# First layer norm moved tile by tile into the node weights, and a later place for the norm in the third graph product

## The diff under test

`TileNorm` holds the norm of one tile, which `MixNorm` had. `node_weights` now calls it for tile t-1 in the pairs of tile t, scales and splits the rows there (`scale_rows` on ScalarE, `split_rows` on GpSimd), and `layernorm("1")` is gone. The bias is added by GpSimd pair by pair instead of by one VectorE addition over all of `res`; the weights are rounded by VectorE instead of ScalarE; the tiles' features are copied into `node_a` by DMA instead of ScalarE, with one `node_a` for both turns; the loops over tiles are unrolled. In `MixNorm` the norm of tile t-1 stands in the late part of tile t, ahead of the wait for tile t's residual.

```diff
+        class TileNorm:
+
+
+            def __init__(self, ctx, tag, past, square=None):
+                self.past = past
+                self.square = sb(f"square{tag}", [P, 2, B, C], ctx=ctx) if square is None else square
+                self.slots = 2 if square is None else 1
+                self.stat = sb(f"stat{tag}", [P, T, 5, B], ctx=ctx)
+                (self.total_ok, self.mean_ok, self.centred, self.squared, self.var_ok, self.rooted, self.rstd_ok,
...
+            def centre(self, v, t):
+                total, mean = self.stat[:, t, 0], self.stat[:, t, 1]
+                nc.vector.tensor_reduce(total, res[:, t], AX.X, ALU.add).then_inc(self.total_ok, 1)
+                v.wait_ge(self.total_ok, self.past + t + 1)
+                nc.vector.tensor_scalar(mean, total, 1.0 / C, None, ALU.mult).then_inc(self.mean_ok, 1)
+                v.wait_ge(self.mean_ok, self.past + t + 1)
+                nc.vector.tensor_tensor(act[:, t], res[:, t], mean.unsqueeze(2).to_broadcast([P, B, C]),
+                                        ALU.subtract).then_inc(self.centred, 1)
+
+            def variance(self, v, t):
+                v.wait_ge(self.squared, self.past + t + 1)
+                nc.vector.tensor_reduce(self.stat[:, t, 2], self.square[:, t % self.slots], AX.X, ALU.add)\
+                    .then_inc(self.var_ok, 1)
+
+            def scale(self, v, t):
+                rstd = self.stat[:, t, 4]
+                v.wait_ge(self.rooted, self.past + t + 1)
+                nc.vector.reciprocal(rstd, self.stat[:, t, 3]).then_inc(self.rstd_ok, 1)
+                v.wait_ge(self.rstd_ok, self.past + t + 1)
+                nc.vector.scalar_tensor_tensor(out=act[:, t], in0=act[:, t], scalar=0.0,
+                                               in1=rstd.unsqueeze(2).to_broadcast([P, B, C]), op0=ALU.max,
+                                               op1=ALU.mult).then_inc(self.act_ok, 1)
...
+            def squares(self, a, t):
+                a.wait_ge(self.centred, self.past + t + 1)
+                if t >= self.slots:
+                    a.wait_ge(self.var_ok, self.past + t + 1 - self.slots)
+                nc.scalar.activation(self.square[:, t % self.slots], act[:, t], ACT.Square).then_inc(self.squared, 1)
+
+            def root(self, a, t):
+                a.wait_ge(self.var_ok, self.past + t + 1)
+                nc.scalar.activation(self.stat[:, t, 3], self.stat[:, t, 2], ACT.Sqrt, scale=1.0 / C,
+                                     bias=tiny[:, 0:1]).then_inc(self.rooted, 1)
...
             def vector_late(self, v, t, u):
+                if t >= 1:
+                    v.wait_ge(self.mix_used, t + 1)
+                    self.norm.centre(v, t - 1)
+                if t >= 2:
+                    self.norm.variance(v, t - 2)
+                if t >= 3:
+                    self.norm.scale(v, t - 3)
                 Mix.vector_late(self, v, t, u)
-                self.centre(v, t)
-                if t >= 1:
-                    self.variance(v, t - 1)
-                if t >= 2:
-                    self.scale(v, t - 2)
 
             def vector_last(self, v):
-                self.scale(v, T - 2)
-                self.variance(v, T - 1)
-                self.scale(v, T - 1)
-                v.wait_ge(self.act_ok, T)
-
-            def normalise(self, a, t):
-                a.wait_ge(self.centred, t + 1)
-                if t >= 2:
-                    a.wait_ge(self.var_ok, t - 1)
-                nc.scalar.activation(self.square[:, t % 2], act[:, t], ACT.Square).then_inc(self.squared, 1)
-
-            def root(self, a, t):
-                a.wait_ge(self.var_ok, t + 1)
-                nc.scalar.activation(self.stat[:, t, 3], self.stat[:, t, 2], ACT.Sqrt, scale=1.0 / C,
-                                     bias=tiny[:, 0:1]).then_inc(self.rooted, 1)
+                v.wait_ge(self.mix_used, T + 1)
+                self.norm.centre(v, T - 1)
+                self.norm.variance(v, T - 2)
+                self.norm.scale(v, T - 3)
+                self.norm.variance(v, T - 1)
+                self.norm.scale(v, T - 2)
+                self.norm.scale(v, T - 1)
+                v.wait_ge(self.norm.act_ok, self.norm.past + T)
...
             def scalar_late(self, a, t, u):
                 Mix.scalar_late(self, a, t, u)
                 if t >= 1:
-                    self.normalise(a, t - 1)
+                    self.norm.squares(a, t - 1)
                 if t >= 2:
-                    self.root(a, t - 2)
+                    self.norm.root(a, t - 2)
 
             def scalar_last(self, a):
-                self.root(a, T - 2)
-                self.normalise(a, T - 1)
-                self.root(a, T - 1)
+                self.norm.squares(a, T - 1)
+                self.norm.root(a, T - 2)
+                self.norm.root(a, T - 1)
...
-        def node_weights(y1, y2):
+        def node_weights(y1, y2, high, low):
...
+                    for t in range(1, T):
+                        sp.wait_ge(turned_ok, 4 * t)
+                        sp.dma_start(node_a[:, :, 0, :], act[:, t]).then_inc(moved, 16)
+                        sp.dma_start(node_a[:, :, 1, :], y1[:, t]).then_inc(moved, 16)
+                        sp.wait_ge(turned_ok, 4 * t + 2)
+                        for k in range(2):
+                            sp.dma_start(node_a[:, :, k, :], y2[:, t]).then_inc(moved_b, 16)
...
+                    def scale_rows(t):
+                        a.wait_ge(norm.act_ok, norm.past + t + 1)
+                        nc.scalar.activation(y1[:, t], act[:, t], ACT.Copy, scale=dinv[:, t:t + 1]).then_inc(y_ok, 1)
+                        a.wait_ge(y_ok, t + 1)
+                        nc.scalar.activation(high[:, t], y1[:, t], ACT.Copy).then_inc(y_high, 1)
+
+                    nc.scalar.activation(node_a[:, :, 0, :], act[:, 0], ACT.Copy)
+                    nc.scalar.activation(node_a[:, :, 1, :], y1[:, 0], ACT.Copy).then_inc(staged, 1)
+                    a.wait_ge(turned_ok, 2)
+                    for k in range(2):
+                        ins = nc.scalar.activation(node_a[:, :, k, :], y2[:, 0], ACT.Copy)
+                    ins.then_inc(staged, 1)
+                    stage_emb(0)
                     for which in range(2):
-                        split_high(0, 0, which)
-                    stage(1)
-                    a.wait_ge(w_in, 48)
-                    for k in range(2):
-                        nc.scalar.activation(w_high[:, k], w_rows[:, k], ACT.Copy).then_inc(w_high_ok, 1)
-                    with a.Fori(0, T // 2) as i:
-                        for u in range(2):
-                            t = 2 * i + u
-                            for unit in range(UNITS):
-                                scale_late(t, u, unit)
-                                if unit == 0:
-                                    wait_apart(a, prod_used, UNITS * t + 2)
-                                    wait_apart(a, scaled_ok, UNITS * t + 2)
-                                    stage_emb((t + 1) % T, 1 - u)
-                                if unit in (2, 4):
-                                    split_high(t + 1, 1 - u, unit // 2 - 1)
-                                if unit == 5:
-                                    stage((t + 2) % T)
+                        split_high(0, which)
+                    nc.scalar.activation(std[:], deg[:], ACT.Sqrt, bias=ones[:, 0:1]).then_inc(std_ok, 1)
+                    a.wait_ge(bias_ps, 1)
+                    nc.scalar.activation(bias, prod[1][:, 0].rearrange("p (t o) -> p t o", t=T), ACT.Copy)\
+                        .then_inc(bias_ok, 1)
+                    a.wait_ge(dinv_ok, 1)
...
+                            if unit == 1 and t >= 2:
+                                scale_rows(t - 2)
+                            if unit in (2, 4) and t < T - 1:
+                                split_high(t + 1, unit // 2 - 1)
+                            if unit == 3 and t >= 1:
+                                norm.squares(a, t - 1)
+                            if unit == 6 and t >= 1:
+                                norm.root(a, t - 1)
+                    norm.squares(a, T - 1)
+                    scale_rows(T - 2)
+                    norm.root(a, T - 1)
+                    scale_rows(T - 1)
...
+                            if t < T - 1:
                                 if unit == 1:
-                                    pe.wait_ge(staged, t + 2)
-                                    turn(node_a, turned_a)
+                                    pe.wait_ge(moved, 32 * (t + 1))
+                                    pe.wait_ge(high_ok, 4 * t + 2)
+                                    turn(turned_a)
                                 if unit == 3:
-                                    turn(node_b, turned_b)
+                                    pe.wait_ge(moved_b, 32 * (t + 1))
+                                    turn(turned_b)
...
+                    def split_rows(t):
```

(178 more changed lines are left out.)

155 lines of the change are left out of this document (30 added, 125 removed).

## What the kernel has to compute

```python
h = jnp.maximum(_layernorm(x, axis=-1), 0.0)
x = x + _L0_gnn_ref(h, adj, embedding, weight, bias)
# L0: A_stack = [I, A, 2 A A - I]; w = einsum('nd,dkio->nkio', embedding, weight)
#     x_g = einsum('knm,bmc->bnkc', A_stack, h)
#     out = einsum('bnki,nkio->bno', x_g, w) + einsum('nd,do->no', embedding, bias)
h = jnp.maximum(_layernorm(x, axis=-1), 0.0)
x = x + _L1_gnn_ref(h, adj, W)
# L1: A_td = A + eye(N); dinv = rsqrt(A_td.sum(1))
#     H = einsum('bmd,nm->bnd', h, dinv * A_td * dinv); out = H @ W.T
h = jnp.maximum(_layernorm(x, axis=-1), 0.0)
...
```

## Baseline

| what | value |
|---|---|
| median of three runs | 2659.04 us |
| profiled execution, its own time | 2660.74 us |
| its span | 2658.9 us |
| TensorE busy, whole span | 2441.4 us (92%) |
| VectorE, ScalarE, GpSimd busy, whole span | 2196.5, 1886.6, 601.3 us |
| node weights: first product of the loop | 170.79 us |
| 201 to 345 us: TensorE, VectorE, ScalarE, GpSimd busy | 138.76, 78.34, 89.65, 92.90 us |
| last product of the node weights | 339.48 us |
| layer norm alone | 345 to 375 us |
| third graph product, first turn to last residual | 376 to 459 us |
| one tile's norm, in the third product | VectorE 0.69 + 0.17 + 0.69 (centre), ScalarE 0.62 (square), VectorE 0.68 (variance), ScalarE 0.29 (root), VectorE 0.19 + 0.69 (scale) |
| one pair's tree on GpSimd | 1.30 + 0.74 + 0.46 + 0.46 + 0.45 us |
| loads of the weights, 1.05 MB in pieces of 256 bytes | DMA engines at work about 152.2 to 158 us |

### Profiler output for the unedited kernel

How to read it: one execution, slowest core, us unless ns; L and a number is a source line. 1 busy time by engine, 2 the same in 40 slices (tenths; PEclk the granted TensorE clock), 3 DMA queues, 4 the chain that set the end, 5 groups by cost and what they waited for, 6 DMA issues and landing times. The chain is left out here.

```text
span 2658.9 us, 47264 instructions
## 1 busy us (share of the span) xinstructions
PE 2441.4 (92%) x14481; PEld 1484.1 (56%) x14481; DVE 2196.5 (83%) x3307; ACT 1886.6 (71%) x3509; POOL 601.3 (23%) x637
## 2 busy tenths in 40 slices
PE   4989947799999999999999999999999997999499
PEld 4779945455555455555545555545555553555277
DVE  5245565899999999999989999999999995999622
ACT  4346652688787788888778878877787875888443
POOL 1026620311121212121121211111121212344300
PEclk9989978899999999999999999999999998999799
DMA  4000000001111110101001011100010101000001
GB/s 114 0 17 0 0 4 28 17 16 21 21 20 21 22 21 18 24 17 24 17 22 20 17 25 17 24 18 21 20 21 21 20 21 44 1 0 0 0 0 32
DMA packets 64899, 51.17 MB, mean 19 GB/s; under 512 B 44488, under 2 KB 46032, under 8 KB 64592
## 3 DMA queue, kind: packets, MB, share of 16 engines
q1 hardware_dynamic: 64720, 48.99, 8.4%
HBM read 44.51 MB, written 4.46 MB: 18 GB/s over the span
## 5 line engine op out<-in xcount | busy, mean ns | idle before, releaser
L1108 ACT ACTIVATE scoreh<-scoreh,lowh 128x1024 f32<-128x1024 f32 x513 | 590.9, 1152 | 235.8 <-DVE lowh L1095 213.5
L1085 DVE TENSOR_TENSOR scoreh<-s_psh,adjs 128x1024 f32<-128x1024 f32 x514 | 624.6, 1215 | 50.4 <-PE s_psh L1055 36.7
L1095 DVE CUSTOM_DVE_ANT_0 scoreh<-scoreh,zeroh 128x1024 f32<-128x1024 f32 x513 | 654.6, 1276 | 0.0
L1065 PE MATMUL turnedh<-ident,scoreh 128*128 128x128 f32 x4096 | 564.9, 281 | 19.5 <-ACT prob_th L1118 13.8
L1118 ACT ACTIVATE prob_th<-turnedh 128x512 f32<-128x512 f32 x1024 | 550.8, 591 | 21.4 <-PE turnedh L1065 19.5
L1065 PEld LDWEIGHTS turnedh<-ident,scoreh 128*128 128x128 f32 x4096 | 439.7, 141 | 214.2 <-issue 136.5
L1075 PE MATMUL o_psh<-prob_th,valuesh 128*64 128x512 f32 x2064 | 499.5, 605 | 0.0
L1354 POOL TENSOR_TENSOR cat<-cat,positive 128x512 f32<-128x512 f32 x130 | 166.4, 1280 | 1010.4 <-ACT positive L1307 1010.4
L1090 DVE TENSOR_SCALAR zeroh<-scoreh 128x1024 f32<-128x1024 f32 x514 | 366.5, 713 | 0.1
L1055 PE MATMUL s_psh<-v_hh,xx_hh 64*128 64x512 f32 x1030 | 260.0, 501 | 11.9 <-issue 8.8
L1055 PEld LDWEIGHTS s_psh<-v_hh,xx_hh 64*128 64x128 f32 x1030 | 96.7, 184 | 303.6 <-issue 192.2
(11 more groups left out here) (229 smaller groups left out, 3905.9 us busy)
## 6 DMA issues: line engine op xcount, KB each, us to landing
rinv_rows<-rinv_line SPq DMA_DIRECT2D x129, 256.0 KB, 4.0
adjs<-in_adj SPq DMA_DIRECT2D x8, 512.0 KB, 7.2
rinv_line<-rinvh SPq DMA_DIRECT2D x129, 2.0 KB, 1.4
res<-in_x SPq DMA_DIRECT2D x8, 256.0 KB, 5.0
res_kept<-res SPq DMA_DIRECT2D x8, 256.0 KB, 2.0
res_again<-res_kept SPq DMA_DIRECT2D x1, 2048.0 KB, 7.9
out<-res_again SPq DMA_DIRECT2D x8, 256.0 KB, 2.6
w_heads<-in_L_gnn_Wh SPq DMA_DIRECT2D x2, 256.0 KB
```

The costliest lines, as they stand in the source:

```text
L1065: ins = nc.tensor.transpose(self.turned[k][:, m * P:(m + 1) * P], self.score[:, j % 4, c:c + P], ident[:])
L1085: nc.vector.tensor_tensor(self.score[:, j % 4, :], self.s_ps[j % 2][:], adjs[:, j, :], ALU.mult)\
L1095: nc.vector.tensor_tensor_reduce(self.score[:, j % 4, :], self.score[:, j % 4, :], self.zero[:, j % 2, :], 1.0, 3.0e38, ALU.add, ALU.min, ...
L1108: nc.scalar.activation(self.score[:, j % 4, :], self.score[:, j % 4, :], ACT.Exp, scale=-1.0, bias=self.low[:, slot, j:j + 1], accum_out=s ...
```

## A guess before measuring

TensorE was taken to bound the node weights, busy 138.76 of 144 us, then idle for 36.26. The terms 22 + 3 + 1.9 + 10 - 2.5 gave 34 us saved: 2625 us, between 2614 and 2639.

## On the chip

Faster: a run takes 1.5% less time than it did.

The changed kernel takes 2618.63 us, the median of four runs (2616.86 to 2624.53), against 2659.2 us (2658.44 to 2660.34): a ratio of 0.9851, 95% interval 0.9834 to 0.9868. That is 40.6 us less; 34 had been forecast.

The account below looks back on a forecast made before the run.

Parts of the forecast that it names:

- The idle time behind the node weights: Behind the node weights: seven tiles' norms hidden in VectorE's and ScalarE's gaps, end at 352.5 instead of 374.6, 22 us saved.
- the chain behind the last tree: Behind the node weights' last pair: one tile's norm, copies and GpSimd's subtraction, 7.1 us with handovers, after the 0.45 add.
- The start: Start of node weights: 4.42 us bias addition goes, VectorE rounds the weights; 168 instead of 170.8, 3 us saved.
- The loop: Node weights' loop: sixteen transposes fewer save 1.9 us; 2.5 us charged for waits on y2's DMA copies and other frictions.
- The third product: Third graph product: TensorE's 11.9 us of waits for node shrink, the one of 5.0 keeping about 2; 10 us saved.
- The way to a slower kernel: Node weights' seven rows: late 256-byte copies or VectorE-GpSimd slowing cost over 5 us each, 2665 us; chance of slower 0.02.

## Looking back

### Why the prediction was right in its sign and range, and 6.4 us too high

The main cause of the 40.6 us: TensorE bounded this part of the kernel and stood idle for 36.3 us while the layer norm ran alone; with seven of eight tiles' norms in the gaps that VectorE, ScalarE and GpSimd have beneath the node weights' products, it is idle for 15.9 us. The second cause is the norm's later place in the third graph product, 82.1 to 68.3 us. Undone one at a time, each took about its share away: with the product's old order put back, the kernel took 2630.75 us, with the product's new order as the only change 2644.2, against 2659.6 of the kernel before beside it. With all else of the change kept but the norms gathered behind the loop, it took 2646.43 us, and TensorE was idle for 41.0.

- **The idle time behind the node weights: 22 us forecast, 20.3 measured, for the norms hidden beneath the products.** The mechanism was right; what the forecast missed is the chain behind the last tree, 7.1 us forecast, 8.7 measured (343.96 to 352.63). GpSimd subtracts another tile's low part in the same microseconds, and VectorE's small multiply takes 0.61 us instead of 0.17 beside it, the scale 1.43 instead of 0.69: together 1.2 of the 1.6 us. With the norms gathered behind the loop the scale takes 1.52 us where it starts within a GpSimd subtraction, and the subtraction 1.75 instead of 1.26 where a VectorE subtraction of two on-chip inputs had started 0.06 us ahead of it. The Trainium skill, page "SBUF — State Buffer", section "SBUF: two separate sides", says that GpSimd and VectorE, when its instruction has two inputs in the on-chip memory and GpSimd's reads it too, share a pair of ports, which the one that starts first holds to its end while the other is blocked. By that rule a scale that starts beside a subtraction ends late by what was left of it; the trace agrees (0.8 us late with 1.0 left in the gathered kernel, 0.7 late with 0.9 left in the changed one), and the one that was first was not lengthened.
- **The start: 3 us forecast, 2.75 measured.** VectorE's chain came as summed, from the weights' landing at 158.1 to the first product at 167.3. In the run with only the product changed, where this code is the old one, the same stretch took 19.1 us instead of 20.6, so up to 1.5 of the 2.75 may be scatter: the product of the bias ran at the low clock before (3.41 us) and not in that run (1.96).
- **The loop: 0.6 us of loss forecast (1.9 gained, 2.5 charged), 1.9 measured. Undersized.** Sixteen transposes went, yet the products took 170.57 us instead of 168.69, so 3.8 us were added. The copies of y2 by DMA made TensorE wait twice, 1.8 us in all, rather than seven times; one wait for VectorE took 0.6. At its start the clock stays at 1.2 GHz for 4.3 us of the products instead of 3.1 (granted clock 0.71 from 167 to 175 us against 0.57, less the idle part), about 0.6 us. Some 0.8 us I could not place.
- **The third product: 10 us forecast, 13.8 measured. This is the step that was mis-sized.** The prediction took the gain from the waits for `node` alone, and those did fall as said, from 11.9 us to 1.9. But in the last two steps of before TensorE also ran at a mean granted clock of 0.84 and 0.75, which means partly at 1.2 GHz: the 36 products of the step from 438.3 us kept it busy for 8.67 us, where 37 take 6.89 at a clock of 1.00. The low clock began with the first instruction behind a wait of 2.2 us in that step. A wait that is taken away gives back its own length and, where the clock had fallen behind it, the slowness of the work that follows. Those two steps gained 7.85 us together, 5.3 of waits and 2.5 of busy time (1.8 and 0.7). The other 1.3 of the 3.8 us that the forecast lacked lie in the six steps ahead: 0.8 in four whose products were busy for 7.93 us with the wait and 7.72 without it, the rest in the first two. With the new order in the last step only, that step gained 3.4 us and the one before it nothing, still at 0.84.
- **The attention over the heads and all behind it: nothing forecast, 4.4 us measured, with 0.7 more ahead of the change.** No instruction differs there. Seven profiles of six kernels took 2182.1 to 2190.4 us for it, in step with the time at the low clock in the attention over the heads (0 to 20.4 us, about 0.4 us for each). TensorE has an idle gap of 2.7 to 3.2 us there once in two batches, with nothing that it waited for, and behind it the clock sometimes falls. Whether this part of the 40.6 belongs to the change is open: the five profiles with the new node weights had 0 to 10.2 us at the low clock, the two with the old ones 17.0 and 20.4, while the changed kernel's own eight executions spread from 2615.5 to 2624.5 us, the shortest at a mean granted clock of 0.974 and the longest at 0.969.

In the code that the change touches, the one term that was too small (3.8 us) and the three that were too large (1.7, 0.3 and 1.3) nearly cancel: 35.5 us measured there with the handover to the attention over the heads, 34 forecast. The way to a slower kernel, 5 us or more lost in each row through the copies or through VectorE and GpSimd, did not come: TensorE was busy for 160.67 of the 163 us from 175 to 338.

### What to carry to other kernels

A stage that runs by itself on engines other than the bounding one is best priced by the bounding engine's idle time in the timeline, minus the chain of the last tile; and hiding it is the whole gain there, for the same work merely gathered in the same block, one tile behind the other, left TensorE idle for longer than before (41.0 against 36.3 us). In a tiled step, put onto the engine's queue first what the bounding engine waits for, and the previous tile's finishing work behind it, where it fits before the next wait. When waits are priced, look at the granted clock just behind them too: here it added 2.5 us to 10.0 of waits.

### What the runs showed of the hardware that I had not expected

- TensorE's clock fell inside a busy stage. Behind waits of 1.4 us in steps of 9.3 it stood at 1.00; behind one of 2.2 us in the next step it fell, with mean clocks of 0.84 and 0.75 in that step and the last. Without the 2.2 us wait it stayed at 1.00 in that step. In the last one, behind waits of 1.9 and 0.7 us, it was 0.85 in the changed kernel and 1.00 in a kernel with the new order in the last step only.
- VectorE and GpSimd delay one another by order of start: the one that came second was late by about what was left of the first (0.5 to 0.8 us on instructions of 128x512), the first kept its time.
- In the attention over the heads TensorE pauses once in two batches for 2.7 to 3.2 us with no wait in the profile. The timeline of the kernel after:

```profile
885.91 0.50 PE L1109 MATMUL s_psh<-v_hh,xx_hh 64*128 64x512 f32 x2 [2.85 <-issue]
...
1319.19 0.80 PE L1109 MATMUL s_psh<-v_hh,xx_hh 64*128 64x512 f32 x2 [2.76 <-issue]
```

  The Trainium skill, page "Runtime: NRT & Kernel Launch", section "Instruction fetch mechanics", says that a taken branch out of the prefetched pages stalls until its target has been fetched. That loop goes round once in two batches, which agrees with the place of these gaps; that they are fetches no run here shows, though the queues marked "instruction" moved 0.02 and 0.01 MB around each of these two gaps. Behind the first of them the clock held at 1.00, behind the second it fell (mean 0.84 from 1318 to 1340 us). The length of the gap does not decide: with the norms gathered behind the loop the clock fell behind none of the three, of 3.13, 2.89 and 2.90 us.
- Two DMA copies of 256 KB each, in pieces of 256 bytes within the on-chip memory, were wanted about 4.6 us after the issue of the first (260.06 and 264.66 us in one row) and landed at a median of 3.5 us each; TensorE waited for them in two rows of seven, for 1.0 us at most.
